# Node degrees from column sums, and the second graph layer's end in fused row steps, in a four-layer graph and expert kernel

## The diff under test

Degrees: VectorE sums the counts over the source blocks into one row of 1536 for each partition (the largest of these sums now also answers whether any count is too large for the product's precision); twelve one-column products, behind the first layer's projection, sum over the partitions. The sums against ones, their turning and ScalarE's copies between them go. Third layer's end: scale and offset by fused steps on VectorE, in pairs of blocks, without GpSimd; the norm of the last layer is applied by ScalarE in place with the residual in it, while VectorE norms columns 0 to 111 by itself for the bit arithmetic, which is rewritten with fewer steps and in groups of four blocks.

```diff
-    ALU_GROUPS = ((0, 4), (4, 8), (8, 10), (10, 12))
+    ALU_GROUPS = ((0, 4), (4, 8), (8, 12))
...
+        into = at(AN + NB * D - N, N)
...
@@ GpSimd
-            for b in range(NB):
-                if b % 2 == 0 and b < NB - 2:
-                    pool.wait_ge(gamma_done, b + 1)
-                    pool.tensor_tensor(hn[:, b % HB, :], hn[:, b % HB, :], l1b_row, ALU.add).then_inc(beta_done, 1)
-                pool.wait_ge(xn_ready, 3 * NB + b + 1)
-                pool.tensor_tensor(x_sb[:, b, :], x_sb[:, b, :], hn[:, b % HB, :], ALU.add).then_inc(added, 1)
@@ TensorE
-            mm(ps[:, 1, 0:1], ones_bf[:], over_bf[:], start=True, stop=True).then_inc(over_ps, 1)
+            mm(ps[:, 1, 0:1], ones_bf[:], over_bf[:], start=True, stop=True)
+            for d in range(NB):
+                last = mm(ps[:, 1, 16 + d:17 + d], into[:, d * P:(d + 1) * P], one_f[:, 0:1], start=True, stop=True)
+            last.then_inc(over_ps, 1)
...
             for d in range(NB):
                 message(d)
-                degree_row(d)
-                if d >= 1:
-                    degree_column(d - 1)
...
-            degree_column(NB - 1)
@@ ScalarE
             for d in range(NB):
                 if d + 2 < NB:
                     count_tile(d + 2)
-                act.wait_ge(cf_used, d + 1)
-                if d >= 1:
-                    act.wait_ge(deg_turned, d)
-                evac(deg_row[0:1, :], ps[0:1, 5, 0:3 * P]).then_inc(deg_row_ready, 1)
...
             for g in range(NB // 2):
-                if 2 * g + 2 < NB:
-                    count_block(2 * g + 2)
-                if g > 0:
-                    norm_rows(m0 + 2 * g - 1, 2 * g - 2, 2 * g, False)
-                if 2 * g + 3 < NB:
-                    count_block(2 * g + 3)
-                if g < NB // 2 - 1:
-                    norm_rows(m0 + 2 * g, 2 * g, 2 * g + 2, True)
-            norm_rows(m0 + NB - 2, NB - 2, NB - 1, False, 1)
-            norm_rows(m0 + NB - 1, NB - 1, NB, False, 2)
+                if g == 0:
+                    count_block(2)
+                    count_block(3)
+                roots(m0 + 2 * g, 2 * g, 2 * g + 2)
+                if 2 * g + 4 < NB:
+                    count_block(2 * g + 4)
+                roots(m0 + 2 * g + 1, 2 * g, 2 * g + 2)
+                act.wait_ge(seen_ready, g + 1)
+                for b in range(2 * g, 2 * g + 2):
+                    nc.scalar.activation(x_sb[:, b, :], x_sb[:, b, :], ACT.Identity, bias=shift[:, b:b + 1],
+                                         scale=rstd_1[:, b:b + 1]).then_inc(xn_ready, 1)
+                if 2 * g + 5 < NB:
+                    count_block(2 * g + 5)
@@ VectorE
-            link(v.tensor_reduce(count_max[:], counts[:], mybir.AxisListType.XY, ALU.max))
+            link(v.tensor_reduce(into, counts[:].rearrange("p b n -> p n b"), AX_X, ALU.add))
+            link(v.tensor_reduce(count_max[:], into, AX_X, ALU.max))
...
             def relu_pair(g0):
...
+                pair = (g0, g0 + 1)
+                done = {}
+                for b in pair:
+                    h = hn[:, b % HB, :]
+                    done[b] = mark(v.scalar_tensor_tensor(out=h, in0=h, scalar=mv[:, b, 0:1], in1=l1g_row,
+                                                          op0=ALU.subtract, op1=ALU.mult))
+                for b in pair:
+                    h = hn[:, b % HB, :]
+                    dve.wait_ge(dve_order, done[b])
+                    done[b] = mark(v.scalar_tensor_tensor(out=h, in0=h, scalar=rstd[:, b:b + 1], in1=l1b_row,
+                                                          op0=ALU.mult, op1=ALU.add))
+                for b in pair:
+                    dve.wait_ge(dve_order, done[b])
+                    done[b] = mark(v.scalar_tensor_tensor(out=x_sb[:, b, :], in0=hn[:, b % HB, :], scalar=0.0,
+                                                          in1=x_sb[:, b, :], op0=ALU.max, op1=ALU.add))
+                for b in pair:
+                    dve.wait_ge(dve_order, done[b])
+                    last = v.bn_stats(stats[:, b, :], x_sb[:, b, :])
+                link(last)
+                row_scales(g0, g0 + 2, True)
+                dve.wait_ge(scales_ready, XG + len(GROUPS) + NB // PAIR + g0 + 2)
+                part = seen[:, g0:g0 + 2, :]
+                v.tensor_scalar(rstd_1[:, g0:g0 + 2], rstd[:, g0:g0 + 2], 1.0, None, ALU.add)
+                link(v.tensor_tensor(part, x_sb[:, g0:g0 + 2, 0:112],
+                                     rstd[:, g0:g0 + 2].unsqueeze(2).to_broadcast([P, 2, 112]), ALU.mult))
+                v.tensor_tensor(part, part, shift[:, g0:g0 + 2].unsqueeze(2).to_broadcast([P, 2, 112]),
+                                ALU.add).then_inc(seen_ready, 1)
...
-            for g in range(NB // 2 - 1):
+            for g in range(NB // 2):
                 sum_block(2 * g)
-                if g > 0:
-                    relu_pair(2 * g - 2)
+                if g in (3, 5):
+                    alu_step(*ALU_GROUPS[g // 2 - 1])
                 link(sum_block(2 * g + 1))
                 row_scales(2 * g, 2 * g + 2, True)
-                if g >= 3 and g % 2 == 1:
-                    alu_group(2 * g - 6, 2 * g - 2)
-            b = NB - 2
-            link(sum_block(b))
-            relu_pair(b - 2)
-            row_scales(b, b + 1)
-            relu_last(b)
-            alu_group(*ALU_GROUPS[1])
-            link(sum_block(b + 1))
-            row_scales(b + 1, b + 2)
-            relu_last(b + 1)
-            alu_group(*ALU_GROUPS[2])
-            alu_group(*ALU_GROUPS[3])
+                dve.wait_ge(scales_ready, XG + len(GROUPS) + NB // PAIR + 2 * g + 1)
+                relu_pair(2 * g)
+            alu_step(*ALU_GROUPS[2])
```

More of the change, by code:

```diff
@@ L173, in gnn_moe_kernel @@
         cf = [work_r[:, a:a + NB * P].rearrange("p (b n) -> p b n", b=NB) for a in (5120, 2048)]
[L174 to L190, removed]
+        into = at(AN + NB * D - N, N)
+        hot = work[:, 1024:1024 + 4 * 48].rearrange("p (b c) -> p b c", b=4)
+        out_oh = work[:, 1216:1216 + 4 * 32].rearrange("p (b k i) -> p b k i", b=4, k=2)
+        rstd_1 = work[:, 1344:1344 + NB]
+        active = work[:, 1360:1360 + NB]
+        is_op = work[:, 1376:1376 + 2 * NB].rearrange("p (b k) -> p b k", b=NB)
+        is_act = work[:, 1408:1408 + 2 * NB].rearrange("p (b k) -> p b k", b=NB)
+        nib_i = work[:, 1440:1440 + NB * 3].bitcast(I32).rearrange("p (b c) -> p b c", b=NB)
+        val_i = work[:, 1488:1488 + NB].bitcast(I32)
+        shift_i = work[:, 1504:1504 + 2 * NB].bitcast(I32).rearrange("p (b k) -> p b k", b=NB)
+        shift_f = work[:, 1536:1536 + 2 * NB].rearrange("p (b k) -> p b k", b=NB)
+        res_i = work[:, 1568:1568 + NB].bitcast(I32)
+        out_ni = work[:, 1584:1584 + 2 * NB].rearrange("p (b k) -> p b k", b=NB).bitcast(I32)
+        seen = work[:, 2048:2048 + NB * 112].rearrange("p (b c) -> p b c", b=NB)
         ident = sb("ident", [P, P])
@@ L206, in gnn_moe_kernel @@
         iota_p = sb("iota_p", [P, 1])
-        key_i = sb("key_i", [P, 16], I32)
-        first_key = sb("first_key", [P, 16])
+        key_i = sb("key_i", [P, 48], I32)
+        first_key = sb("first_key", [P, 48])
         block_col = sb("block_col", [P, NB])
@@ L231, in gnn_moe_kernel @@
         over = sb("over", [P, 1], I32)
-        ones_r = work_r[:, 4096:4096 + P]
         deg_inv = base_f[:, 0:NB]
@@ L294, in gnn_moe_kernel @@
         g0_ps = sem("g0_ps")
-        deg_ps = sem("deg_ps")
         logits_read = sem("logits_read")
@@ L392, in gnn_moe_kernel @@
         l1_read = sem("l1_read")
[L393 to L396, removed]
+        seen_ready = sem("seen_ready")
         fin_ready = sem("fin_ready")
@@ L446, in _ @@
             sp.dma_start(w1v[:, NE - 1:NE], w1d[:, NE - 1:NE]).then_inc(w1_in, 16)
-            sp.wait_ge(cf_used, NB)
+            sp.wait_ge(out_ps, NB)
             sp.dma_start(w1v[:, w1_cut:NE - 1], w1d[:, w1_cut:NE - 1]).then_inc(w1_in, 16)
@@ L507, in _ @@
             pool.iota(iota_i[:], pattern=[[1, P]], base=0, channel_multiplier=0).then_inc(consts_ready, 1)
-            pool.iota(key_i[:], pattern=[[-1, 16]], base=16, channel_multiplier=0).then_inc(consts_ready, 1)
+            pool.iota(key_i[:], pattern=[[0, 3], [1, 16]], base=-32, channel_multiplier=0).then_inc(consts_ready, 1)
             pool.iota(iota_pi[:], pattern=[[1, 1]], base=0, channel_multiplier=1).then_inc(consts_ready, 1)
@@ L748, in message @@
                                 for rows in (rows_hi, rows_lo[0]):
-                                    mm(bank, cf_rest0[:, r, :], rows[:, r, :], start=False, stop=False)
+                                    last = mm(bank, cf_rest0[:, r, :], rows[:, r, :], start=False, stop=False)
+                            last.then_inc(rest_used, 1)
                     if d == 0:
@@ L754, in message @@
                 last.then_inc(out_ps, 1)
-            def degree_row(d):
-                if d >= 1:
```

(95 more changed lines are left out.)

11 lines of the change are left out of this document (removed).

## The computation

```python
def _L0_gnn_ref(h, img_feats, batch_ids, src, dst, ...):
    ...
    h1 = h @ Wn + bn
    neigh = jax.ops.segment_sum(h1[src], dst, num_segments=N)
    msg = neigh + img @ Wim + bim
    return jax.nn.relu(jnp.concatenate([msg, h1], axis=1) @ Wap + bap)

def _L1_gnn_ref(x, edge_index, w_self, w_neigh, bias, gamma, beta):
    agg = jax.ops.segment_sum(x[s], d, num_segments=n)
    cnt = jax.ops.segment_sum(jnp.ones(s.shape[0], x.dtype), d, num_segments=n)
    agg = agg / jnp.maximum(cnt, 1.0)[:, None]
    h = x @ w_self.T + agg @ w_neigh.T + bias
    mu = jnp.mean(h, axis=-1, keepdims=True)
    var = jnp.mean(jnp.square(h - mu), axis=-1, keepdims=True)
    hn = (h - mu) * jax.lax.rsqrt(var + LN_EPS) * gamma + beta
    return jax.nn.relu(hn)

def _L1_ffn_ref(x_bd):
    hot = x_bd > 0.5
    first16 = lambda off: jnp.argmax(hot[..., off:off + 16], axis=-1).astype(jnp.int32)
    lo, hi, sa = first16(64), first16(80), first16(96)
    val = lo + 16 * hi
    ...                                   # shift left or right by sa, if columns 0, 39, 40 say so
    out = x_bd.at[..., 128:144].add(add_lo)       # one-hot of the low four bits, times 2
    return out.at[..., 144:160].add(add_hi)       # of the high four bits

x = x + _L0_gnn_ref(_layernorm(x), ...)
x = x + _L0_ffn_ref(_layernorm(x)[None], ...)[0]  # 8 experts, the best 2 of each row
x = x + _L1_gnn_ref(_layernorm(x), edge_index, ...)
x = x + _L1_ffn_ref(_layernorm(x)[None])[0]
```

## Where the time went without the edit

| what | before |
|---|---|
| median of 3 runs | 855.77 us (854.87 to 857.41) |
| profiled execution: its own time, its span | 859.61 us, 857.7 us |
| TensorE busy | 732.0 us (85%) |
| VectorE busy | 480.2 us (56%) |
| ScalarE busy | 287.9 us (34%) |
| GpSimd busy | 167.3 us (20%) |
| chain that ended last | PE 67%, DVE 12%, issue 10%, DVEq 6%, DMA 2%, ACT 2% |

### Its profile

How to read it: one execution, slowest core, us unless ns; L and a number is a source line. 1 busy time by engine, 2 the same in 40 slices (tenths; PEclk the granted TensorE clock), 3 DMA queues, 4 the chain that set the end, 5 groups by cost and what they waited for, 6 DMA issues and landing times.

```text
span 857.7 us, 11006 instructions
## 1 busy us (share of the span) xinstructions
PE 732.0 (85%) x3204; PEld 423.5 (49%) x3205; DVE 480.2 (56%) x1297; ACT 287.9 (34%) x372; POOL 167.3 (20%) x152
## 2 busy tenths in 40 slices
PE   3899888888989999999997399999980999999910
PEld 2573233233444466666756266666650445767710
DVE  4219999997601221223133647677774851577797
ACT  4439888860231112212111022222221541243210
POOL 5000000000000000000000137777756500031120
PEclk9978999999999999899987579999995999999965
DMA  9500000004000000000006923334326700000102
GB/s 315 180 0 2 1 1 1 1 2 149 0 24 1 0 1 26 25 25 23 4 25 224 402 98 115 111 118 122 111 85 187 255 0 1 2 1 1 51 0 98
DMA packets 29601, 59.73 MB, mean 70 GB/s; under 512 B 3473, under 2 KB 9489, under 8 KB 29170
## 3 DMA queue, kind: packets, MB, share of 16 engines
q1 hardware_dynamic: 23426, 41.53, 13.4%
q0 software_dynamic: 4400, 14.42, 5.8%
q10 hardware_dynamic: 1728, 3.15, 1.0%
HBM read 44.67 MB, written 14.42 MB: 69 GB/s over the span
## 4 chain that ended last, share of the span: by engine, by line
PE 67%; DVE 12%; issue 10%; DVEq 6%; DMA 2%; ACT 2%; POOLq 0%; ACTq 0%
PE ps L740 6%; PE ps L871 6%; PE ps L726 5%; PE ps L932 5%; PE ps L706 5%; PE ps L946 5%; PE ps L889 5%; DVEq L1298 5%; PE ps L753 4%; PE ps L752 4%; PE ps L964 4%; PE ps L963 3%; PE ps L608 3%; DVE counts L1302 3%; PE ps L576 2%
## 5 line engine op out<-in xcount | busy, mean ns | idle before, releaser
L1029 ACT ACTIVATE arena<-arena,img_bias 128x1536 f32<-128x1536 f32 x72 | 111.3, 1573 | 17.4 <-PE ps L637 16.2
L520 POOL DMA_INDIRECT work<-tokens_dram,tok x24 | 23.8, 990 | 477.2 <-DVE tok L1531 471.7
L649 PE MATMUL ps<-arena 128*128 128x288 bf16 x384 | 65.6, 294 | 16.4 <-DVE counts L1302 15.6
L987 ACT ACTIVATE work_r<-counts 128x1536 fp32r<-128x1536 uint16 x24 | 35.4, 1480 | 123.0 <-PE ps L767 93.4
L1469 DVE SCALAR_TENSOR_TENSOR arena<-ps,arena 128x512 f32<-128x512 f32 x12 | 8.3, 692 | 117.5 <-PE ps L753 117.5
L871 PE MATMUL ps<-arena,work 128*128 x248 | 64.5, 406 | 6.7 <-issue 5.4
L649 PEld LDWEIGHTS ps<-arena 128*128 128x128 bf16 x384 | 30.8, 98 | 78.0 <-DVE arena L1292 37.4
L1292 DVE TENSOR_TENSOR arena<-arena,win 128x2304 bf16<-128x2304 int16 x48 | 64.9, 1352 | 0.0
L637 PE MATMUL ps<-arena,work 128*32 128x384 f32 x576 | 62.7, 508 | 0.3 <-DVE loose L1320 0.3
L752 PE MATMUL ps<-rows_hi,work_r 128*128 128x512 f32 x144 | 61.1, 425 | 0.0
L963 PE MATMUL ps<-rows_hi,work_r 128*128 128x512 f32 x144 | 60.6, 421 | 0.0
(11 more groups left out here) (250 smaller groups left out, 1185.8 us busy)
## 6 DMA issues: line engine op xcount, KB each, us to landing
expert_rows_dram<-work SPq DMA_DIRECT2D x31, 256.0 KB, 2.0
arena<-in_x_dram SPq DMA_DIRECT2D x6, 1024.0 KB, 8.4
arena<-in_w_dram SPq DMA_DIRECT2D x1, 4096.0 KB, 20.2
tokens_dram<-arena ACTq DMA_DIRECT2D x12, 256.0 KB, 2.0
arena<-in_wim_dram SPq DMA_DIRECT2D x1, 2048.0 KB, 15.1
arena<-in_wap_dram SPq DMA_DIRECT2D x1, 2048.0 KB
arena<-in_w_dram SPq DMA_DIRECT2D x1, 2048.0 KB, 9.2
arena<-in_b_dram SPq DMA_DIRECT2D x1, 2048.0 KB, 21.8
```

Source lines behind the costliest of these rows:

```text
L649: last = mm(ps[:, 2 + (q // GC) % 4, 0:WW], oh_lo[pair % 4][:, a, :, c], oh_win[pair % 4][:, a, :, c], start=(q % GC == 0), stop=(q % GC = ...
L1029: nc.scalar.activation(tanh_t[u][:, m, :], node_proj[:, m, :], ACT.Tanh, bias=img_bias[:, m, bass.ds(r, 1)]).then_inc(tanh_sb, 1)
```

## Expected

TensorE's first-layer chain and VectorE at the end were taken to set the end: 855.8 - 15.2 (messages) + 1 (one-column products) - 15.5 (end) = 826 us, less 2 us for the clock: 824 us, range 815 to 832.

## Timing with the edit

The edit saved 4.8% of the run time.

The changed kernel takes 816.18 us (813.0 to 816.51, 4 runs) against 856.51 us (854.87 to 857.41, by now 4 runs): a ratio of 0.952 (95% interval 0.949 to 0.955), 40.3 us. The forecast was 824 us (815 to 832).

A forecast was written before the change was run, and what follows sets the result against it.

The forecast's parts named there:

- 15.2 us off the message stage: First layer, to the twelfth message's end: removing 11 sums of 0.69 us and 10 turnings of 0.76 us saves 15.2 us.
- 2 us for the clock: Messages behind router products: without narrow turning, some of a first part's 6.47 against 3.63 us may return, taken as 2 us.
- The router, the token store and the weight loads behind it all start that much earlier: Behind the twelfth message: the work there starts earlier by the 15.2 us saved in the messages.
- The strided sum: VectorE, degrees: costs about the earlier maximum's 19.3 us, mostly hidden where VectorE then waited 19.9 us for TensorE.
- The twelve one-column products: TensorE, where it idled 3.1 us for ScalarE: they cost some 2.8 us, counted as 1 us.
- VectorE finish at 837 us: Third layer's end, VectorE the bound: ends at 837 instead of 854.5 us, last store 2 us more; gain 15.5 us.
- The strongest way to slower: Strided sum at a quarter of the maximum's rate takes 77 us, TensorE waits some 38 us: 862 us; chance of slower 0.03.

## Review

### Why the prediction was right in direction and range, and 8 us too slow

The main cause of the gain of 40.3 us: TensorE no longer sums and turns the degrees on the chain that sets the end, and VectorE ends the third layer in 17.7 us behind the last aggregation product instead of 36.4 us. With the degrees' part alone the kernel took 0.968 of the time before, with the end's part alone 0.982, and the product, 0.951, is the whole's 0.952.

- The forecast took 15.2 us off the message stage, as 11 wide groups (the sums against ones, 384 columns) and 10 narrow ones (the turning, one row and one column) of removed products, and 2 us for the clock. The stage shrank by 21.7 us, from 159.9 to 138.2 us. The removed products were priced rightly: with the wide ones put back the stage took 142.6 us against 134.8 us for a kernel without them and with as many slow stretches, 11 times 0.70 us. **What failed is the size of what hung on the narrow products**: the router's products and transposes behind them were slower too (1.88 against 1.68 us, 1.02 against 0.87 us: 1.55 us in the stage, which the forecast had at nothing), and the stretches behind router groups at a lowered granted clock had cost 10.1 us in the trace before and cost 5.1 us in the one after. That is 5.0 us where 2 were forecast. Part of it is chance from one execution to the next: three traces with narrow products lost 10.1, 8.4 and 5.0 us, five without lost 1.7 to 5.1 us, so the means differ by 4.8 us; the trace before is of an execution of 859.61 us, above the median of 856.51. With the narrow products put back and doubled the stage lost 15.7 us. The direction is shown, the size in one execution is not fixed.
- "The router, the token store and the weight loads behind it all start that much earlier" held, but the way from the last message to the first expert product also shrank, from 38.0 to 35.1 us. Before, a wide group and two narrow ones, 0.69 + 0.76 + 0.75 = 2.2 us, stood between the last message and the last router products. The sum had left them out; they are 2.2 of the 2.9 us.
- The strided sum was priced at the 19.3 us of the maximum before it. It took 31.77 us for the same 18,432 elements: 1.72 ns each instead of 1.05. This step was wrong by 12.4 us and did not matter, since VectorE still waited 8.31 us for TensorE behind it. Why the sum is slower stays open: it differs from the maximum in the stride, but also in adding and in writing 1,536 results, and no run changed one of these alone. The Trainium skill says in "SBUF — State Buffer", section "Door 1: The DMA port swizzle", that each access that crosses to a new 16-byte line of SBUF pays a penalty; the elements here lie 3,072 bytes apart, and the trace agrees in direction, no more.
- The twelve one-column products were taken at 2.8 us and a net cost of 1 us; they took 2.82 us, and from the first projection to the next products after the transposes TensorE needed 45.9 us instead of 46.2, as with the end's part alone, which has no such products. They were hidden in the wait for ScalarE, so the net cost was nothing.
- At the end the forecast had VectorE finish at 837 us with TensorE's blocks where they were, and 2 us more for the larger store. The last product came at 818.1 us before; 17.7 us behind that is 835.8 us. The store costs 1.5 us more. So 17.2 us came where 15.5 were forecast. What it is made of: with GpSimd kept busy beside it again, VectorE's end grew by 7.4 us (each addition of 1.26 us that met a small step, usually 0.16 us, held it for 1.0 to 1.3 us); the kernel before shows four such steps behind its last product, 4.0 us above their usual length. With the last two blocks taken one by one it grew by 4.5 us. The bit steps went from 14.4 us, in three, 2 us of it beside GpSimd, to 6.7 us, in two; that share is read from the traces and was not run by itself. By these figures some 14 of the 18.7 us are accounted for, an estimate; the kernel before also still had the norm of blocks 8 and 9 to do when the last product came, and what that is worth was not tried.
- The rule behind the steps stretched beside GpSimd: the Trainium skill says in "SBUF — State Buffer", section "Who interferes with whom", that a VectorE instruction with two SBUF inputs contends with a GpSimd instruction that reads SBUF, and that the pair of ports they share is an exclusive lock. The five held steps with two inputs in SBUF, 1.04 to 1.24 us beside additions of 1.26 us, agree. Two inputs are not the only way to be held: two steps with a single input from SBUF took 1.21 and 1.28 us beside such additions instead of 0.15 and 0.17.
- Left over: the middle, from the first expert product to the last aggregation product, took 325.7 us instead of 323.6. It lies between 323.6 and 327.2 us in nine traces, 324.6 or more in all that have the degrees' part. The forecast took it as unchanged. Between the two traces 0.9 us of it lies between the last expert product and the third layer's first projection, 1.0 us in that projection; what lengthens them was not tried.
- The sum of the misses: 4.5 us in the messages, 2.9 us on the way to the experts, 1.0 us for the hidden one-column products and 1.7 us at the end, less 2.1 us in the middle, are 8.0 us. The measured gain exceeds the forecast one by 8.5 us (40.3 against 31.8).

The strongest way to slower, a strided sum at a quarter of the maximum's rate, did not come: the sum ran at 0.61 of it.

### What to carry to other kernels

Count narrow products on TensorE with what runs behind them: here 0.76 us of them also slowed the next group of small products by 0.15 to 0.20 us, and in these traces the lowered clock behind it was commoner and longer (7.8 us lost in the mean of three traces against 3.0 us in the mean of five), while wide products of 0.70 us cost only themselves. On a chain of tiny dependent VectorE steps, take blocks together, since a step on one column costs what one on two does, and keep GpSimd still. A dearer instruction (31.8 us for 19.3) cost nothing here, in a place where its engine had 19.9 us to wait.

### What the runs showed of the hardware that was not expected

- A sum over 12 values of 16 bits that lie 3,072 bytes apart runs at 1.72 ns for each value read (31.77 us for 18,432), a maximum over the same table in order at 1.05 ns (19.34 us).
- TensorE's granted clock fell to 0.50 (1.2 of 2.4 GHz) in stretches in which TensorE was busy all the time. With no one-column products behind the messages, behind 1.7 us of the router's eight-column products, the next message's first ten products took 6.4 us instead of 4.7 in nine of twenty places; behind one-column products and the router's (2.6 us together, 3.3 us or more with twice as many) they took 6.4 to 8.0 us in fourteen of sixteen.
- An addition of 1.26 us on GpSimd held a VectorE step on two to eight columns for 1.0 to 1.3 us, steps with a single input from SBUF among them, while a pass of 512 columns with one of its two tensor inputs in PSUM ran beside such an addition at its usual 0.75 us (from 778.57 us, with GpSimd adding from 777.80 to 779.08 us).
